# Local token mixing by bands and key sums, with two reorderings of the first stages and of attention

**Profile.** How to read it: one execution, slowest core, us unless ns; L and a number is a source line. 1 busy time by engine, 2 the same in 40 slices (tenths; PEclk the granted TensorE clock), 3 DMA queues, 4 the chain that set the end, 5 groups by cost and what they waited for, 6 DMA issues and landing times.

```text
span 1022.0 us, 17391 instructions
## 1 busy us (share of the span) xinstructions
PE 949.0 (93%) x5656; PEld 766.2 (75%) x5656; DVE 664.5 (65%) x1686; ACT 511.1 (50%) x1217; POOL 414.3 (41%) x416
## 2 busy tenths in 40 slices
PE   5889969999999997999999889999999999979998
PEld 4668855767676875888888777888787878768887
DVE  6879576357574577667666545667766676745653
ACT  4577731403122234666666664444766666664443
POOL 4333523112012247766767410004766666621110
PEclk9899979999999998999999999999999999999999
DMA  6202013000000000000000020000000000100101
GB/s 248 73 1 62 21 42 108 1 0 1 0 0 1 1 22 0 2 23 0 21 0 28 16 93 23 4 4 23 1 2 22 0 21 0 35 15 17 32 24 45
DMA packets 15236, 26.32 MB, mean 26 GB/s; under 512 B 1162, under 2 KB 11776, under 8 KB 14416
## 3 DMA queue, kind: packets, MB, share of 16 engines
q1 hardware_dynamic: 15184, 25.68, 7.7%
HBM read 20.53 MB, written 2.10 MB: 22 GB/s over the span
## 4 chain that ended last, share of the span: by engine, by line
PE 74%; DVE 9%; ACT 6%; issue 4%; POOL 4%; SPq 2%; DMA 1%; DVEq 0%; ACTq 0%; POOLq 0%
PE bank L1540 31%; PE bank L1874 6%; PE bank L1687 5%; PE bank L1829 5%; PE bank L1735 5%; PE bank L1839 4%; PE bank L1853 4%; ACT probs L1406 2%; PE bank L1816 2%; PE bank L1864 2%; SPq L342 1%; PE bank L1698 1%; PE bank L1947 1%; PE bank L1808 1%; POOL scanned L410 1%
## 5 line engine op out<-in xcount | busy, mean ns | idle before, releaser
L1406 ACT ACTIVATE probs<-bank,row_min 128x256 f32<-128x256 f32 (+1 forms) x256 | 111.6, 463 | 122.6 <-DVE row_min L998 122.6
L542 POOL TENSOR_TENSOR norms<-norms,minus_half 128x16 f32<-128x16 f32 x32 | 93.6, 2924 | 2.7
L998 DVE CUSTOM_DVE_ANT_0 bank<-bank,mask 128x256 f32<-128x256 f32 (+1 forms) x256 | 90.8, 429 | 5.7 <-PE bank L1829 5.6
L1540 PE MATMUL bank<-wqkv_hi,x_hi 128*128 128x512 f32 x192 | 82.5, 430 | 1.8 <-DVE rot L974 1.1
L1540 PE MATMUL bank<-wqkv_lo,x_hi 128*128 128x512 f32 x192 | 76.3, 398 | 0.0
L1540 PE MATMUL bank<-wqkv_hi,x_lo 128*128 128x512 f32 x192 | 75.9, 395 | 0.0
L1135 DVE SCALAR_TENSOR_TENSOR hidden<-bank,lcols,hidden 128x512 f32<-128x512 f32 (+1 forms) x48 | 36.0, 750 | 50.9 <-PE bank L1540 28.2
L1839 PE MATMUL bank<-ident,probs 128*128 128x128 f32 x448 | 61.5, 279 | 3.7 <-ACT probs L1406 3.7
L524 POOL TENSOR_TENSOR q_tok<-rot 128x512 f32<-128x512 f32 x32 | 41.3, 1290 | 57.7 <-DVE rot L974 57.7
L1540 PE MATMUL bank<-t_hi,wm_hi 128*128 128x512 f32 x160 | 63.6, 397 | 0.0
L1540 PE MATMUL bank<-t_lo,wm_hi 128*128 128x512 f32 x160 | 63.5, 397 | 0.0
(11 more groups left out here) (240 smaller groups left out, 2642.5 us busy)
## 6 DMA issues: line engine op xcount, KB each, us to landing
w_stage<-in_wm_l_dram SPq DMA_DIRECT2D x8, 534.0 KB, 3.7
w_stage<-in_wqkv_dram SPq DMA_DIRECT2D x2, 1536.0 KB, 7.9
out_dram<-stream SPq DMA_DIRECT2D x8, 256.0 KB, 2.4
emb<-in_ctx_dram SPq DMA_DIRECT2D x1, 1536.0 KB, 6.7
inner<-in_w_gate_dram SPq DMA_DIRECT2D x1, 1152.0 KB, 10.1
stream<-in_x_dram SPq DMA_DIRECT2D x2, 512.0 KB, 5.6
stream<-in_x_dram SPq DMA_DIRECT2D x1, 1024.0 KB, 12.5
ew<-in_pos_bias_dram SPq DMA_DIRECT2D x1, 1024.0 KB, 11.3
```

The costliest lines, as they stand in the source:

```text
L542: pool.tensor_tensor(norms[:, 2, :], norms[:, 1, :], minus_half[:, :], ALU.pow).then_inc(c_rn, 1)
L998: dve.tensor_tensor_reduce(logits, logits, mask[:, 2 * P - nk:2 * P], 1.0, FAR, ALU.add, ALU.min, row_min[:, w % 2, 2 * i + e:2 * i + e + ...
L1406: act.activation(probs[:, i, e, 0:nk], logits, ACT.Exp, bias=row_min[:, w % 2, h:h + 1], scale=-1.0, accum_out=row_sum[:, w % 2, h:h + 1]) ...
L1540: ins = pe.matmul(out, stationary, moving, start=(first and i == 0), stop=(last and i == len(terms) - 1))
```

**Timings so far.**

| what | value |
|---|---|
| time, median of 3 runs | 1028.35 us (1028.14 to 1028.93) |
| the profiled execution's own time | 1023.85 us |
| its span | 1022.0 us |
| TensorE matmul (PE) busy | 949.0 us, 93% of the span |
| VectorE (DVE) busy | 664.5 us, 65% |
| ScalarE (ACT) busy | 511.1 us, 50% |
| GpSimd (POOL) busy | 414.3 us, 41% |
| mean granted TensorE clock | 0.987 |
| TensorE's share of the chain that ended last | 74% |

**Computes.**

```python
# B, T, D = 4, 512, 256; S = 64
def _aft_local(emb, wq, bq, wk, bk, wv, bv, wo, bo, pos_bias):
    q = emb @ wq + bq
    k = emb @ wk + bk
    v = emb @ wv + bv
    mask = (jnp.abs(idx[:, None] - idx[None, :]) < S).astype(pos_bias.dtype)
    w = pos_bias * mask                       # zero beyond the band
    max_k = jnp.max(k, axis=1, keepdims=True)
    max_w = jnp.max(w, axis=1, keepdims=True)
    ek = jnp.exp(k - max_k)
    ew = jnp.exp(w - max_w)                   # beyond the band: exp(-max_w) of its query
    num = jnp.einsum('tj,bjd->btd', ew, ek * v)
    den = jnp.einsum('tj,bjd->btd', ew, ek)
    y = jax.nn.sigmoid(q) * num / den
    return y @ wo + bo
...
# windowed attention, window of 128 tokens, 8 heads of 64
attn = jax.nn.softmax(sim, axis=-1)
out = jnp.einsum('bhwij,bhwjd->bhwid', attn, bv)
```

**Modification.** For a tile of 128 keys, only the queries within 63 tokens of it can see an entry of `ew_t` that is not the value beyond the band. The near queries of a tile (`SPAN`) are multiplied as before; the other queries (`BEYOND`) get the tile's sum of `ek` or `ekv` over its keys, times one value per query. The sums are split in rounded halves (`key_sums`), transposed, and added to each output by one fp32r matmul of 96 rows. `beyond` is filled once from rows of `ew_t` by 15 small DMAs and split on GpSimd. Besides this, the transposes of the embedding come before the first two of the bias, one norm of the first stage is divided with other work in between, some GpSimd work of the first stages changes place, and in attention the row sums are transposed at the end of their own window, in bank 3, and not in the next.

```diff
+SPAN = ((0, 192), (64, 320), (192, 512), (320, 512))
+BEYOND = ((0, 192, 512), (1, 0, 64), (1, 320, 512), (2, 0, 192), (3, 0, 320))
+FAR_ROWS = 96
...
+            sp.wait_ge(e_beyond, 1)
+            sp.wait_ge(e_tp_out, TT)
+            for j, q0, q1 in BEYOND:
+                for part in range(3):
+                    row = 32 * part + j
+                    sp.dma_start(beyond_raw[row:row + 1, q0:q1], ew_t[0:1, j, q0:q1]).then_inc(pos_in, 16)
...
+            pool.memset(beyond_raw[:, :], 0.0).then_inc(e_beyond, 1)
             rstd_of(0)
-            rstd_of(1)
-
             pool.wait_ge(wg_in, 16)
             for k in range(KR):
+                if k == 1:
+                    rstd_of(1)
...
+            rstd_of(NB)
             pool.wait_ge(wx_in, 64)
...
             pool.wait_ge(aft_in, 48)
-            rstd_of(NB)
             keep_emb(0)
+            pool.wait_ge(a_xs, 3 * NB)
+            pool.memset(sum_parts[:, :, :, :].bitcast(F32), 0.0).then_inc(e_beyond, 1)
+            pool.wait_ge(pos_in, 16 + 3 * 16 * len(BEYOND))
+            pool.tensor_scalar(beyond[:, :], beyond_raw[:, :], 1.0, 0.0, ALU.mult, ALU.add)\
+                .then_inc(e_beyond, 1)
+            pool.wait_ge(e_beyond, 3)
+            pool.tensor_tensor(beyond[64:FAR_ROWS, :], beyond_raw[64:FAR_ROWS, :],
+                               beyond[64:FAR_ROWS, :].bitcast(F32), ALU.subtract).then_inc(e_beyond, 1)
+            pool.wait_ge(e_beyond, 4)
             rstd_of(NB + 1)
...
+            def key_sums(b):
+
+                if isinstance(b, int) and b == 0:
+                    dve.wait_ge(e_beyond, 2)
+                dve.wait_ge(b_ekv, 2 * b + 2)
+                for i, src in enumerate((ek, ekv)):
+                    dve.tensor_reduce(key_sum[:, KD * i:KD * i + KD, :].rearrange("p m j -> p (m j)"),
+                                      src[:, :, :].rearrange("p m (j k) -> p (m j) k", k=P), AX_X, ALU.add)\
+                        .then_inc(b_sums, 1)
+                if not (isinstance(b, int) and b == 0):
+                    dve.wait_ge(b_tk, 5 * b)
+                for i, part in enumerate((0, 2)):
+                    dve.wait_ge(b_sums, 5 * b + 2)
+                    dve.tensor_scalar(sum_parts[:, :, part, 0:TT], key_sum[:, :, :], 1.0, None, ALU.mult)\
+                        .then_inc(b_sums, 1)
+                dve.wait_ge(b_sums, 5 * b + 3)
+                dve.tensor_tensor(sum_parts[:, :, 1, 0:TT], key_sum[:, :, :],
+                                  sum_parts[:, :, 0, 0:TT].bitcast(F32), ALU.subtract).then_inc(b_sums, 1)
...
             dve.wait_ge(a_tp, 2)
-            norm(1, 1)
+            norm_stats(1, 1)
             dve.wait_ge(col_in, 16)
...
             dve.tensor_scalar(m4sp[:, :], fb_tmp[:, 2, :], -4.0, None, ALU.mult).then_inc(fb_vec, 1)
+            norm_apply(1, 1, False)
+            conv_taps(0, 0)
...
             keys_values(0)
             residual(NB - 1)
+            key_sums(0)
             dve.wait_ge(ctx_last, 16)
             embed(1, NB + 1)
...
                     a_low(b + 1)
+                    key_sums(b + 2)
...
+                act.wait_ge(b_tk, 5 * b + 5)
+                if not (isinstance(b, int) and b == 0):
+                    act.wait_ge(b_aft, 4 * b)
+                act.activation(sums_t[0:FAR_ROWS, :], bank[0][0:FAR_ROWS, :], ACT.Copy).then_inc(b_tk_out, 1)
...
+                pe.wait_ge(b_sums, 5 * b + 5)
+                for g in range(2 * KD):
+                    ins = pe.transpose(bank[0][0:FAR_ROWS, g * P:(g + 1) * P],
+                                       sum_parts[:, g, :, :].rearrange("p s j -> p (s j)").bitcast(F32), ident[:, :])
+                ins.then_inc(b_tk, 1)
...
-                        for j in range(TT):
-                            ins = pe.matmul(bank[2 + (2 * m + i + 2) % 4][:, :], src[:, j, m * P:(m + 1) * P],
-                                            ew_t[:, j, :], start=(j == 0), stop=(j == TT - 1))
-                        ins.then_inc(b_aft, 1)
+                        for j in (0, 2, 1, 3):
+                            q0, q1 = SPAN[j]
+                            pe.matmul(out[:, q0:q1], src[:, j, m * P:(m + 1) * P], ew_t[:, j, q0:q1],
+                                      start=(j == 0), stop=False)
+                        if m == 0 and i == 0:
+                            pe.wait_ge(b_tk_out, 5 * b + 5)
+                            if isinstance(b, int) and b == 0:
+                                pe.wait_ge(e_beyond, 4)
+                        g = KD * i + m
+                        pe.matmul(out[:, :], sums_t[0:FAR_ROWS, g * P:(g + 1) * P], beyond[0:FAR_ROWS, :],
+                                  start=False, stop=True).then_inc(b_aft, 1)
...
+            transpose_emb(0)
             bias_by_key(0)
             bias_by_key(1)
-            transpose_emb(0)
...
                 score_pairs(n, w)
                 if prev:
-                    transpose_sums(n - 1)
                     weigh_values(n - 1, (w - 1) % TT)
...
                 transpose_probs(n, w, KI - 1)
+                transpose_sums(n)
                 if two:
                     qkv(n + 2, (w + 2) % TT, 2)
```

More of the change, by code:

```diff
@@ L166, in build @@
         lrstd = sb("lrstd", [P, 2, TT], stack=st2)
+        key_sum = sb("key_sum", [P, 2 * KD, TT], stack=st2)
+        sum_parts = sb("sum_parts", [P, 2 * KD, 3, 32], F32R, stack=st2)
+        sums_t = sb("sums_t", [P, 2 * KD * P], F32R, stack=st2)
+        above_scan = sb("above_scan", [P, 352], stack=st2)
+        beyond_raw = sb("beyond_raw", [P, T], stack=st2)
+        beyond = sb("beyond", [P, T], F32R, stack=st2)
         st2.close()
@@ L224, in build @@
             "a_xs0 a_xs a_scan a_gh a_o a_res")
-        (e_band, e_max, e_neg, e_exp, e_tp, e_tp_out) = signals("e_band e_max e_neg e_exp e_tp e_tp_out")
+        (e_band, e_max, e_exp, e_tp, e_tp_out, e_beyond, b_sums) = signals(
+            "e_band e_max e_exp e_tp e_tp_out e_beyond b_sums")
         (b_emb, b_embo, b_tp, b_tp_out, b_full, b_kmax, b_kbias, b_ek, b_ekv, b_eq, b_tk, b_tk_out, b_aft, b_den,
@@ L851, in _ @@
             dve.tensor_scalar(m4sp[:, :], fb_tmp[:, 2, :], -4.0, None, ALU.mult).then_inc(fb_vec, 1)
+            norm_apply(1, 1, False)
+            conv_taps(0, 0)
+            conv_taps(0, 1)
+            low_part(1, a_tp_out, a_tp_lo)
+            conv_low(0, 0)
+            conv_taps(0, 2)
+            conv_low(0, 1)
             conv_low(0, 2)
@@ L859, in largest_bias @@
                 dve.wait_ge(e_max, 1)
-                dve.tensor_scalar(ew_stat[:, :, 1], ew_stat[:, :, 0], -1.0, None, ALU.mult).then_inc(e_neg, 1)
+                dve.tensor_scalar(ew_stat[:, :, 1], ew_stat[:, :, 0], -1.0, None, ALU.mult).then_inc(e_max, 1)
             def recur(b):
@@ L910, in _ @@
             a_low(0)
+            key_sums(1)
             dve.wait_ge(wx_lo, 7)
@@ L1250, in _ @@
             taps(0)
+            gelu_gate(0)
             transposed_out(1)
-            gelu_gate(0)
             act.wait_ge(fb_vec, 4)
@@ L1285, in _ @@
                 betas(b)
-            act.wait_ge(e_neg, 1)
+            act.wait_ge(e_max, 2)
             for t in range(TT):
@@ L1321, in by_token @@
                     h = i % 2
-                    act.wait_ge(b_tk, 4 * b + i + 1)
+                    act.wait_ge(b_tk, 5 * b + i + 1)
                     act.activation(dst[:, 2 * h:2 * h + 2, :],
@@ L1338, in mlp_x @@
                                    bias=cols[:, C_B1 + c:C_B1 + c + 1]).then_inc(b_relu, 1)
+            transposed_emb(0)
             bias_transposed(0)
             bias_transposed(1)
-            transposed_emb(0)
             bias_transposed(2)
@@ L1425, in sums_transposed @@
                 act.wait_ge(c_ot_out, n)
-                act.activation(rsum_t[:, :], bank[2][:, :], ACT.Copy).then_inc(c_rt_out, 1)
+                act.activation(rsum_t[:, :], bank[3][:, :], ACT.Copy).then_inc(c_rt_out, 1)
             def window(n, w, l, prev, one, two, three):
@@ L1430, in window @@
                 exps(n, w, 1)
-                if prev:
-                    sums_transposed(n - 1)
                 exps(n, w, 2)
@@ L1446, in window @@
                 probs_transposed(n, w, KI - 1)
+                sums_transposed(n)
                 if two:
@@ L1529, in _ @@
                     window(n0 + NT - TT + w, w, l, True, w < 3, w < 2, False)
-                sums_transposed(n0 + NT - 1)
                 with act.Fori(0, NB - 1) as b:
@@ L1683, in mix_tokens @@
                     for i, src in enumerate((ek_tok, ekv_tok)):
+                        out = bank[2 + (2 * m + i + 2) % 4]
                         if m == 0:
-                            pe.wait_ge(b_tk_out, 4 * b + 2 * i + 2)
-                        for j in range(TT):
-                            ins = pe.matmul(bank[2 + (2 * m + i + 2) % 4][:, :], src[:, j, m * P:(m + 1) * P],
-                                            ew_t[:, j, :], start=(j == 0), stop=(j == TT - 1))
```

(16 more changed lines are left out.)

**After the run.** Faster: a run takes 3.1% less time than it did.

The changed kernel takes 994.95 us, the median of four runs (994.56 to 999.37), against 1028.24 us before; the ratio is 0.9686 with a 95% interval of 0.9663 to 0.971. That is 33 us less. The prediction was 1006 us, with a range of 998 to 1014.

What follows compares the result with a forecast made beforehand. The prediction took TensorE to bound the cross-attention. Its savings, 18 (later batches) + 3 (attention) + 2 (transposes) - 1 (batch 0) = 22 us, gave 1006 us, range 998 to 1014.

Steps and rivals of the forecast that it cites:

- the later batches: Cross-attention mixing, batches 1 to 3: narrower matmuls on TensorE save about 6 us each, 18 us.
- attention: Moving the transposed sums out of the middle of the exponentials brings forward the normalised keys: 3 us over both layers.
- batch 0: First batch's mixing: new sums precede batch 1's embedding on VectorE, ratios end about as late; 0 to +2 us.
- turning the bias and embedding transposes round: Order of the bias and embedding transposes: turning it round gives about 2 us.
- The row copies: Fifteen small row copies should land before the mixing wants them.
- the slow end: Row copies delay batch 1's embedding through GpSimd's queue, late norm starves first products: over 22 us, about 1033; slower 0.02.
- The starting norm: The divided norm at the kernel's start can go either way by 1 or 2 us.

**Why the prediction missed.**

The direction was right and the size was not: 22 us forecast, 33 measured, so that 994.95 us lies just under the range of 998 to 1014.

**The main cause of the 33 us is two things of like size: TensorE's narrower mixing, and a pause in the first stages that had little to do with it.** The kernel before with nothing but the new mixing took 1015.34 us against 1028.7, 13.4 us less. With all reorderings and the old mixing it took 1009.53 us, 19.2 less, of which the move of attention's row sums, which alone gave 1022.03 us, has 6.7, and the first stages by subtraction 12.5. The sum of the prediction was 18 for the later batches, 3 for attention, 2 for the transposes and 1 us taken off for batch 0.

**Right: the later batches.** The prediction took 6 us off each of batches 1 to 3. The trace has 1.62 us for the near columns and 0.24 us for the added matmul of each output, 7.44 us in place of 14.00, and 187.5 us from the low half of batch 0's MLP input (`a_lo`), made behind its mixing, to the first exponential of attention where there were 205.0: 17.5 us.

**Wrong: the first stages, the step that failed.** The prediction put "turning the bias and embedding transposes round" at 2 us and passed over the reciprocal deviation that the change moves ahead on GpSimd; all first-stage edits together gave 12.5 us. Before, GpSimd rounded weights from 121.16 to 129.06 us while the embedding of batch 0 waited for a deviation of 1.2 us behind them; VectorE sat idle for 8.8 us, then did the embedding, the gated inputs and the residual, and TensorE waited 8.7 us for that residual. With the deviation first, the wait is 1.7 us. With that one move undone the changed kernel took 1005.64 us in place of 994.95 and waited 7.2 us there, so the move is worth 10.7 us by the medians and 9.9 by the ratios to the kernel before beside each. With only the order of the transposes undone it took 999.39 us, 4.4 more. The two add to more than 12.5; both shorten the same pause, so they need not add. The error came from reading TensorE's queue around the transposes, and not what ended its longest wait.

**Part of that gain is the clock.** In the kernel before TensorE was nearly idle from 129.5 to 138.3 us (0.15 us busy), and the granted clock of the 10.9 us behind it was 0.82. In the kernel with all reorderings and the old mixing, the clock was 1.00 from 130 to 190 us, and the mean clock of its four runs was 0.988 to 0.992, against 0.980 to 0.985 of the kernel before beside it. How much of the 12.5 us is clock and how much is wait was not measured apart. The Trainium skill, TensorE: Matmul & The Clock Gate, section What's actually happening, says that the throttled state is the default and that activity lifts it; the trace agrees, with 0.56 granted over the 6.8 us that follow the 6.5 us wait in batch 0, close to the lower level of 1.2 GHz.

**Wrong in size: batch 0.** The prediction counted 0 to 2 us lost, since the key sums come ahead of the embedding and the ratios on VectorE and the two ratios would end about as late as before. That step was right. From the first transpose of the keys to the end of the second ratio the traces have 17.2 us before and 18.1 with the new mixing, with the reorderings and without: 0.9 us more. The key sums took 2.8 us (with three small steps, where the prediction counted four), and the mixing, now short, cannot give its 6 us since TensorE waits for the second ratio (6.5 us, 0.6 before). Not seen was what follows: the projection behind this wait ran at a granted clock of 0.56 and took 6.67 us in place of 3.73, another 2.9 us. That makes 3.8 us. In the trace of the new mixing with the old order, the stretch from the first key maximum to the first `a_lo` grew by 5.6 us; the other 1.8 are 24 products behind the old pause, which took 7.57 us against 5.82 at a lower granted clock (0.65 against 0.82), though the pause was 8.7 us in both, so they can't be laid to the mixing.

**The row copies** landed at 155.0 us and their split was done at 157.0, as the mixing reached it at 157.2. They held up GpSimd's queue, which is the mechanism of the slow end that the prediction named, but with three copies in place of fifteen the ratios ended just 1.9 us earlier, 1.6 of it because the key sums had begun earlier, and the time was 997.7 us, no better. So they are not the main cost of batch 0, and the 1033 us of that slow end, a loss of 27 us that no sum supports, was far off.

**Wrong in size: attention, 3 us against 6.7.** The mechanism forecast was that the normalised keys come sooner. The prediction read 3.9 us of waits between 440 and 600 us, while the first layer had 8.4 in all. Before, VectorE waited 31.6 us in 30 waits for the copied row sums, ahead of the output scaling and of those keys; after, these waits are gone and TensorE's waits for the keys fell from 8.4 us in six to 6.7 in two in the first layer. Yet waits for the copied keys rose from 0.8 us to 2.1, so the traces show the shorter stretch (205.2 against 208.9 us) and not all of its reason: part of it may be a dip of the clock to 0.95 and 0.88 at 570 to 590 us, absent after, with another of 0.83 near 890 us in its place. Behind the first layer the traces differ by 0.5 us, so some 2.5 of the 6.7 us has no place in them, and how much of the 6.7 is waits and how much clock stays open.

**The starting norm** was given 1 or 2 us either way. The second batch of products began at 28.8 us against 29.7, a gain of 0.9, and it was not timed by itself.

**The profiled execution** that the rows came from was 4.4 us faster than the median of its kernel, and had a granted clock of 1.00 from 70 to 80 us, where the traces of the kernel before with only the new mixing and with only attention's move had 0.72 and 0.83. A saving read from it leaves out what a change does to the pauses that a usual run has.

**What to carry to other kernels.**

Look first at the longest wait of the busiest engine and follow it back through every queue to the small operation that began it: here moving 1.2 us of GpSimd work ahead of 7.9 us of weight rounding was worth about 10 us, and cutting the mixing by half 13.4. A shorter matmul stage gives its time only where nothing else ends last; in the first batch the serial ratios on VectorE kept it. Count a pause of TensorE at its length and at the slower work behind it, and size a small gain against several runs, not one trace.

**What the runs showed of the hardware that was not expected.**

- Small SBUF-to-SBUF row copies issued one after another from one queue took 0.59 us each to issue, 0.63 us apart, and 1.7 us to land. Fifteen filled 9.5 us of the queue.
- After a wait of 6.5 us TensorE did 16 small matmuls in 6.67 us at a granted clock of 0.56, and after one of 6.3 us in 5.12 us at 0.72; in the kernel before, after 0.6 us, in 3.73 us at 1.00.
- A kernel's mean granted clock moved with its pauses: 0.971 to 0.978 with the wait of 8.7 us in the first stages and the one of 6.5 us in batch 0, 0.980 to 0.985 with the first alone (the kernel before), 0.986 to 0.988 with the second alone (unprofiled runs of the changed kernel), 0.988 to 0.992 with neither. Within one kernel (before with only the new mixing) 0.978 went with 1013.26 us and 0.971 with 1018.38 us.
- VectorE's four normalising steps took 2.56 us while GpSimd rounded weights, and 1.39 us while it did not. The Trainium skill, SBUF — State Buffer, section Who interferes with whom, names the port pair that VectorE and GpSimd share as the only thing that engines contend for in SBUF. The trace agrees as far as VectorE slowed when GpSimd worked.
